# Sparse attention kernel: index queries in two buffers by parity, and a new order of the work of TensorE, ScalarE and VectorE

**Profiler page.** The page is one execution under the profiler, slowest core; times in us unless marked ns, Lnnn a source line. Parts: engine busy times, 40 slices in busy tenths (PEclk is TensorE's granted clock), DMA queues, the critical chain, the costliest instruction groups (busy, mean ns, idle before and its releaser), DMA issues. The chain is left out here.

```text
span 2587.3 us, 51829 instructions
## 1 busy us (share of the span) xinstructions
PE 2416.6 (93%) x14316; PEld 2028.0 (78%) x14316; DVE 1999.3 (77%) x8829; ACT 1731.8 (67%) x2267; POOL 1398.5 (54%) x914
## 2 busy tenths in 40 slices
PE   7999999999579999999999999999999987999999
PEld 5887878788457787888887878888777876888888
DVE  6777787777458888888888888888888884666665
ACT  5454554545278888888888888888888863334343
POOL 3223323232478888888888888888888850000000
PEclk9999999999889999999999999999999998999999
DMA  4347465665941111341112511114311111212121
GB/s 124 92 145 195 122 182 147 166 159 150 241 156 50 45 49 49 103 140 45 45 44 64 178 49 49 49 49 129 114 49 48 45 33 39 66 57 65 57 67 47
DMA packets 222991, 239.52 MB, mean 93 GB/s; under 512 B 34784, under 2 KB 167904, under 8 KB 222944
## 3 DMA queue, kind: packets, MB, share of 16 engines
q1 hardware_dynamic: 222944, 238.96, 32.9%
HBM read 142.30 MB, written 96.60 MB: 92 GB/s over the span
## 5 line engine op out<-in xcount | busy, mean ns | idle before, releaser
L1547 PE MATMUL zp<-ik,iq 128*128 128x512 f32 x2048 | 568.3, 405 | 93.8 <-DMA iq<-iq_scratch 66.5
L1661 ACT ACTIVATE relus<-zp 128x1024 f32<-128x1024 f32 x512 | 514.3, 1019 | 66.1 <-PE zp L1547 64.1
L1547 PEld LDWEIGHTS zp<-ik,iq 128*128 128x128 f32 x2048 | 360.9, 190 | 182.1 <-issue 83.4
L1819 DVE MAX8 cand<-sc 128x8 f32<-128x32 f32 x4096 | 401.7, 187 | 0.1
L1779 POOL TENSOR_TENSOR u<-u,relus 128x1024 f32<-128x1024 f32 x127 | 306.1, 2410 | 18.2
L1774 POOL TENSOR_TENSOR u<-u,relus 128x1024 f32<-128x1024 f32 x127 | 305.5, 2405 | 18.2
L1771 POOL TENSOR_TENSOR u<-u,tie 128x1024 f32<-128x1024 f32 x127 | 304.6, 2398 | 10.6
L1668 ACT ACTIVATE relus<-relus,iw 128x1024 f32<-128x1024 f32 x256 | 295.4, 1154 | 12.2
L1531 PE MATMUL op<-v,pTh 128*128 128x256 f32 x1024 | 300.4, 293 | 0.1
L1533 PE MATMUL op<-v,pTh 128*128 128x256 f32 x1024 | 287.7, 281 | 0.0
L1532 PE MATMUL op<-v,pTl 128*128 128x256 f32 x1024 | 287.5, 281 | 0.0
(11 more groups left out here) (212 smaller groups left out, 6576.8 us busy)
## 6 DMA issues: line engine op xcount, KB each, us to landing
iq<-iq_scratch SPq DMA_DIRECT2D x128, 256.0 KB, 3.8
qT<-qT_scratch SPq DMA_DIRECT2D x64, 256.0 KB, 2.7
kT<-kT_scratch SPq DMA_DIRECT2D x64, 256.0 KB, 4.0
v<-v_scratch SPq DMA_DIRECT2D x32, 512.0 KB, 5.9
xaa<-in_x SPq DMA_DIRECT2D x16, 512.0 KB, 3.5
xra<-in_x SPq DMA_DIRECT2D x16, 512.0 KB, 6.3
csa<-in_cs_t SPq DMA_DIRECT2D x16, 512.0 KB, 6.2
x_scratch<-xoa SPq DMA_DIRECT2D x16, 512.0 KB, 5.5
```

The lines of the kernel that those rows point to most:

```text
L1547: ins = pe.matmul(zp[:, n % 2, k * KN:(k + 1) * KN], iq[:, part, head, :], ik[:, keys], start=(part == 0), stop=(part == 1))
L1661: act.activation(relus[:, head, keys], zp[:, n % 2, :], ACT.Relu).then_inc(relu_set, 1)
L1819: n = step(dve.max(ranks[:, g, :], quads[:, g // (BLOCK // GRP), g % (BLOCK // GRP), :, :]))
```

**Old kernel.**

- median of 3 runs: 2588.49 us (2587.66 to 2588.99)
- the profiled execution, its own time: 2589.12 us
- its span in the trace: 2587.3 us
- granted TensorE clock, mean: 0.987
- TensorE matmul busy: 2416.6 us (93%)
- VectorE busy: 1999.3 us (77%)
- ScalarE busy: 1731.8 us (67%)
- GpSimd busy: 1398.5 us (54%)
- score matmuls, L1547, 2048 of them: 568.3 us busy, 93.8 us idle before them, 66.5 of it until the index queries landed
- load of the index queries, 128 transfers: 3.8 us from issue to landing

**Computes.**

```python
iq = (x @ w_iq.T + b_iq).reshape(B, S, IDX_HEADS, IDX_DIM)      # 4 heads of 64
ik = x @ w_ik.T + b_ik
iw = x @ w_iw.T + b_iw
head_scores = jax.nn.relu(jnp.einsum('bqhd,bkd->bhqk', iq, ik))
index_scores = jnp.einsum('bhqk,bqh->bqk', head_scores, iw)
_, top_idx = jax.lax.top_k(index_scores, 64)
...
attn_bias = jnp.where(mask, 0.0, -jnp.inf)
logits = jnp.einsum('bqd,bkd->bqk', Q, K) * scale + attn_bias
attn = jax.nn.softmax(logits, axis=-1)
attn_out = jnp.einsum('bqk,bkd->bqd', attn, V)
return attn_out @ w_o.T + b_o
```

**Modification.** The index queries get a second buffer, `iq_odd`, and a semaphore for each parity. The load for tile i+2 goes first in the loading queue's pass i and waits until the score units of tile i are done, where it waited for those of tile i+1. On TensorE the last two banks of logits of a tile move to the end of a pass, with the first two score units of the next tile straight behind them; logits bank 0, score units 3 and 6 change places with their neighbours. On ScalarE the last two relus and the weighting between them move over the border of a pass, their order against the other pieces being the same. On VectorE 52 instead of 48 of the 64 group maxima stand ahead of the first two masks, the third mask moves behind the first round of selection, two rounds move ahead of the maximum over the later ranks, and the last low part of the probabilities stands after 16 instead of 24 groups.

```diff
--- before.py
+++ after.py
@@ -99,7 +99,7 @@
         w.iq = sb(outer, nc, "iq", [P, 2, IH, P], FP32R)
         w.iw = sb(outer, nc, "iw", [P, 2, IH])
         w.ik_loaded = [sem(outer, nc, f"att_ik{half}_loaded") for half in range(2)]
-        w.iq_loaded = sem(outer, nc, "att_iq_loaded")
+        w.iq_loaded = [sem(outer, nc, f"att_iq{parity}_loaded") for parity in range(2)]
         w.iw_loaded = [sem(outer, nc, f"att_iw{parity}_loaded") for parity in range(2)]
         with ExitStack() as proj:
             w.wqkh = sb(proj, nc, "wqkh", [P, DC, 2 * D], FP32R)
@@ -372,7 +372,7 @@
                         for a in range(2):
                             sp.dma_start(f32(w.iq[a * ID:(a + 1) * ID, :, :, :]),
                                          d.iq[0:1, :, :, :, :].rearrange("t part d h q -> (t d) part h q")
-                                         ).then_inc(w.iq_loaded, 16)
+                                         ).then_inc(w.iq_loaded[0], 16)
                 for tile in range(2):
                     sp.dma_start(w.iw[:, tile, :], d.iw[:, tile:tile + 1, :].rearrange("p t h -> p (t h)")
                                  ).then_inc(w.iw_loaded[tile], 16)
@@ -1338,7 +1338,8 @@
 
         kT = buf("kT", [P, 2, DC, SEQ], FP32R)
         v = buf("v", [P, 2, TB, D], FP32R)
-        ik, iq = w.ik, w.iq
+        ik = w.ik
+        iq = [w.iq, buf("iq_odd", [P, 2, IH, P], FP32R)]
         qT = buf("qT", [P, 2, 2, DC, P], FP32R)
         iw = w.iw
         x1t = buf("x1t", [P, D])
@@ -1440,14 +1441,14 @@
                         sp.dma_start(f32(v[:, part, n * 4:(n + 1) * 4, :]),
                                      d.v[part, :, bass.ds(row, 4), :]).then_inc(v_loaded[n], 16)
 
-            def load_iq(i):
+            def load_iq(i, parity):
                 i = at(i)
-                if positive(i):
-                    sp.wait_ge(z_done, at(i * NU))
+                if not isinstance(i, int) or i > 1:
+                    sp.wait_ge(z_done, at((i - 1) * NU))
                 for a in range(2):
-                    sp.dma_start(f32(iq[a * ID:(a + 1) * ID, :, :, :]),
+                    sp.dma_start(f32(iq[parity][a * ID:(a + 1) * ID, :, :, :]),
                                  d.iq[bass.ds(i, 1), :, :, :, :].rearrange("t part d h q -> (t d) part h q")
-                                 ).then_inc(iq_loaded, 16)
+                                 ).then_inc(iq_loaded[parity], 16)
 
             def load_iw(i, parity):
                 i = at(i)
@@ -1477,13 +1478,12 @@
             def tile(i, b, j, parity, started=2, more=2, first=False, last=False):
 
                 if more > 1:
+                    load_iq(i + 2, parity)
                     load_iw(i + 2, parity)
                 if j == TB - 2 and not last:
                     load_ik(b + 1, 0)
                 if j == 1 and not first:
                     load_v(b, (0, 1))
-                if more > 1:
-                    load_iq(i + 2)
                 if j == TB - 2 and not last:
                     load_ik(b + 1, 1)
                 if j == 1 and not first:
@@ -1512,7 +1512,7 @@
 
             load_q(0, 0)
             load_k(0, (0, 1))
-            load_iq(1)
+            load_iq(1, 1)
             load_k(0, (2, 3))
             batch(0, first=True)
             with sp.Fori(1, BATCH - 1) as b:
@@ -1532,11 +1532,11 @@
                 pe.matmul(to, ll, rh, start=False, stop=False)
                 return pe.matmul(to, lh, rl, start=False, stop=stop)
 
-            def score_unit(i, n):
+            def score_unit(i, n, parity):
 
                 head, half = UNITS[n]
                 if n == 0:
-                    pe.wait_ge(iq_loaded, (i + 1) * 32)
+                    pe.wait_ge(iq_loaded[parity], (i // 2 + 1) * 32)
                 if n % (NU // 2) == 0:
                     pe.wait_ge(ik_loaded[half], (i // TB + 1) * 32)
                 if not isinstance(i, int) or i > 0 or n > 1:
@@ -1544,7 +1544,7 @@
                 for k in range(2):
                     keys = slice(half * HALF + k * KN, half * HALF + (k + 1) * KN)
                     for part in range(2):
-                        ins = pe.matmul(zp[:, n % 2, k * KN:(k + 1) * KN], iq[:, part, head, :], ik[:, keys],
+                        ins = pe.matmul(zp[:, n % 2, k * KN:(k + 1) * KN], iq[parity][:, part, head, :], ik[:, keys],
                                         start=(part == 0), stop=(part == 1))
                 ins.then_inc(z_done, 1)
 
@@ -1594,44 +1594,43 @@
 
             def tile(i, parity):
 
-                if live(i - 2):
-                    logits(i - 2, parity, (2,))
-                    logits(i - 2, parity, (3,))
+                if live(i + 1):
+                    score_unit(i + 1, 0, 1 - parity)
+                    score_unit(i + 1, 1, 1 - parity)
                 if live(i - 1):
                     logits(i - 1, 1 - parity, (0,))
-                if live(i + 1):
-                    score_unit(i + 1, 0)
-                    score_unit(i + 1, 1)
                 if live(i - 2):
                     transposes(i - 2, 0)
                 if live(i - 1):
                     logits(i - 1, 1 - parity, (1,))
                 if live(i + 1):
-                    score_unit(i + 1, 2)
+                    score_unit(i + 1, 2, 1 - parity)
                 if live(i - 2):
                     transposes(i - 2, 1)
+                if live(i + 1):
+                    score_unit(i + 1, 3, 1 - parity)
+                if live(i - 2):
                     values(i - 2, 0)
-                if live(i + 1):
-                    score_unit(i + 1, 3)
-                if live(i - 2):
                     transposes(i - 2, 2)
                 if live(i + 1):
-                    score_unit(i + 1, 4)
+                    score_unit(i + 1, 4, 1 - parity)
                 if live(i - 2):
                     values(i - 2, 1)
                     transposes(i - 2, 3)
                 if live(i + 1):
-                    score_unit(i + 1, 5)
+                    score_unit(i + 1, 5, 1 - parity)
+                    score_unit(i + 1, 6, 1 - parity)
                 if live(i - 2):
                     values(i - 2, 2)
-                if live(i + 1):
-                    score_unit(i + 1, 6)
                 if live(i - 1):
                     check(i - 1)
                 if live(i - 2):
                     values(i - 2, 3)
                 if live(i + 1):
-                    score_unit(i + 1, 7)
+                    score_unit(i + 1, 7, 1 - parity)
+                if live(i - 1):
+                    logits(i - 1, 1 - parity, (2,))
+                    logits(i - 1, 1 - parity, (3,))
 
             pe.wait_ge(const_set, 7)
             tile(-1, 1)
@@ -1698,10 +1697,6 @@
                 act.activation(redo[:], pt[0:1, 0:1], ACT.Sign, bias=due[0:1, :], scale=-1.0).then_inc(redo_set, 1)
 
             def tile(i, parity):
-                if live(i):
-                    relu(i, 6)
-                    weight(i, 1, 1, parity)
-                    relu(i, 7)
                 if live(i - 2):
                     exponentials(i - 2, parity)
                 if live(i + 1):
@@ -1730,6 +1725,9 @@
                 if live(i + 1):
                     relu(i + 1, 5)
                     weight(i + 1, 2, 1, 1 - parity)
+                    relu(i + 1, 6)
+                    weight(i + 1, 1, 1, 1 - parity)
+                    relu(i + 1, 7)
 
             act.wait_ge(const_set, 7)
             tile(-1, 1)
@@ -1924,35 +1922,33 @@
                 if live(i):
                     dve.wait_ge(s_set, 2 * i + 2)
                     dve.memset(dve_gate[:, NKN:NKN + 1], 0.0)
-                    groups = group_best(mine, range(0, 24))
+                    groups = group_best(mine, range(0, 16))
                 if live(i - 2):
                     low(i - 2, 3)
                 if live(i):
-                    groups = group_best(mine, range(24, 48))
+                    groups = group_best(mine, range(16, 52))
                 if live(i - 1):
                     checked(i - 1, sc[:, 1 - parity, :])
                     mask(i - 1, (0,))
                     mask(i - 1, (1,))
                 if live(i):
-                    groups = group_best(mine, range(48, 64))
-                if live(i - 1):
-                    mask(i - 1, (2,))
-                if live(i):
+                    groups = group_best(mine, range(52, 64))
                     n = round_best(0, groups)
                     n = round_taken(0, n)
                 if live(i - 1):
+                    mask(i - 1, (2,))
                     mask(i - 1, (3,))
                     negative_maximum(i - 1)
                 if live(i):
                     n = round_best(1, n)
                     n = round_taken(1, n)
+                    n = round_best(2, n)
+                    n = round_taken(2, n)
+                    n = round_best(3, n)
                     later = best_of_later_ranks(groups)
                 if live(i - 2):
```

(3 more changed lines are left out.)

**Estimate beforehand.** TensorE was taken to bound the attention stage. Removing its index-query wait gave at most 64 x 1.0 = 64 us; with a fifth off, 64 x 0.83 = 53 us, so 2588 - 53 = 2535 us, range 2517 to 2566 us.

**Outcome.** The kernel now needs 2.6% less time.

| | before | after |
|---|---|---|
| median, runs taken side by side | 2588.07 us | 2520.57 us (2519.64 to 2524.49) |
| ratio, 95% interval | | 0.9743 [0.973, 0.9755] |
| span in the trace | 2587.3 us | 2517.8 us |
| TensorE matmul busy, share | 2416.6 us (93%) | 2410.5 us (96%) |

The account below looks back on a forecast made before the run.

Parts of the forecast that it names:

- That the wait is one for the load's latency, and can be removed: TensorE's wait for the index queries, caused by the single buffer, 1.0 us a tile, goes with two buffers.
- The size a tile: Gain on TensorE in each of 64 tiles: a wait of 1.0 us, of which 0.83 us was counted, 53 us.
- the deduction: A fifth taken off the 64 us, since part should come back as waits among the other engines; 53 us left.
- The bound of 64 us: Most to be had from TensorE's waits for the index queries: 64 x 1.0 = 64 us, giving 2524 us.
- The tile's length: Time for a tile of 128 queries between 1200 and 1500 us: about 300 / 14 = 21.4 us.
- The "issue" wait at the check: TensorE's wait at the check between 1200 and 1500 us, read as 5.1 us in all.
- That the load is issued a whole tile earlier: With two buffers the index-query load is issued a whole tile earlier, so TensorE's wait of 1.0 us goes.
- That the new order keeps enough work between the logits and the transposes: On TensorE two score units (2.11 us) and one bank still cover mask, maximum and exponentials, as before.
- the feared loss: Later masks delay exponentials and logits banks; TensorE waits 1.2 us a tile, 2601 us; slower by over 0.2%: 0.08.

**Why the prediction was right.**

The forecast was 2535 us, with a range of 2517 to 2566 us; the kernel went from 2588.07 to 2520.57 us.

**The main cause.** Before the change TensorE, which bounds the attention stage, waited 14.0 / 14 = 1.0 us in every tile for the index queries, since their one buffer could be filled only after the last score unit of the tile before. A second buffer with the load issued earlier takes the wait away. With that alone, and the order of all engines untouched, the kernel took 2521.61 us, against 2520.57 us with the whole change; their ratios to the kernel before are 0.9748 [0.973, 0.9766] and 0.9743 [0.973, 0.9755]. The new order adds nothing that these runs can tell from zero; some 5 us could hide in them.

**That the wait is one for the load's latency, and can be removed: right.** Four more matmuls a tile put in front of that wait (0.92 us a tile, 59 us in all) raised the time of the kernel before by 0.15% only, and the wait fell from 57.7 to 3.5 us in all between 760 and 2100 us. So nothing but the load held TensorE there. From the issue of the load to the first matmul that uses it there were 4.8 us, and the three banks of logits in front of it kept TensorE busy for only 4.0 of them. Each tile's load is two transfers, issued one behind the other, and the profile lists each at 256.0 KB; so 512 KB are moved a tile, and not the 256 KB named ahead of the prediction. A transfer takes 3.8 us from issue to landing. The Trainium skill's page "DMA: Bandwidth & Descriptors", section "Anatomy of one DMA — SWDGE (gpsimd) path", says that a transfer on GpSimd's path has a fixed cost of about 2 us, most of it spent on confirming that the last byte has landed, besides the time of its bytes. By its formula 256 KB would take an estimated 2.6 us. These loads go by SyncE's queue instead, and the trace has 3.8 us for each of the two; a single load of 256 KB on the same queue, that of Q, has 2.7 us. The measured figures decide.

**The size a tile: the wait was read rightly, the deduction from it was not.** The sum was 64 tiles at 1.0 us, less a fifth for waits of the other engines that should appear. (The 0.83 us a tile that it used take off a sixth; a fifth would give 51 us and 2537.) Nothing came back: the tile, counted from the first exponentials to the last, went from 21.90 to 20.87 us, 1.03 us less. The other engines' waits were not a sign that they would hold TensorE up. In 300 us VectorE's wait for ScalarE shrank from 28.4 to 15.1 us when TensorE became quicker; ScalarE's wait for the maximum, the other one the deduction named, stayed (12.9 and 13.1 us), and cost TensorE's matmuls nothing. After the change TensorE has matmuls in flight in all of a stretch of 108 us. This term made 64 - 53 = 11 of the 14 us by which the forecast of 2535 us was too long; the rest is the next point.

**The bound of 64 us: wrong.** The prediction held that at most 64 us were to be had, 1.0 us a tile. The gain was 67.5 us in the medians and 69.5 us between the spans, of which the steady tiles gave 64.6 us. The bound left out the filling of the pipeline. Two waits for the index queries there were much longer, 4.94 and 3.85 us, the second of them with only one bank of logits ahead of it:

```profile
727.69 6.46 PE L1547 MATMUL zp<-ik,iq 128*128 128x512 f32 x16 [4.94 <-DMA iq<-iq_scratch]
745.58 2.74 PE L1547 MATMUL zp<-ik,iq 128*128 128x512 f32 x8 [3.85 <-DMA iq<-iq_scratch]
```

Without these 8.8 us the first exponentials start 5.0 us sooner; part of the rest turned into waits for ScalarE's relu, which rose from 5.6 to 10.6 us. The other traces agree: the first exponentials start at 764.1 to 766.2 us with one buffer and at 759.6 to 761.8 us with two. The page of the profile before the change had all waits together, 66.5 us, so that even the bound could have been read higher.

In the steady tiles the idle time understates a wait a little. Of the waits before the change 57.7 us in 60 lie behind 766 us, 0.96 us each, yet the tile shrank by 1.03 us. Logits matmuls follow each other by 0.23 us and overlap:

```profile
1316.17 0.39 PE L1532 MATMUL lp<-kT,qT 128*128 128x512 f32 x1
1316.40 0.40 PE L1533 MATMUL lp<-kT,qT 128*128 128x512 f32 x1
```

The first score matmul behind them starts at 1317.63, 1.23 us after the last of these, so that an estimated 1.23 - 0.23 = 1.0 us is lost where the row shows 0.84 us of idle time. In the whole kernel TensorE's busy time fell by 6.1 us and its idle time by 63.4 us, 69.5 us together.

The range reached down to 2517 us, 7 us beyond the bound of 2524, without a reason given; that the result, itself beyond the bound, lies in it owes something to luck.

Two readings were rough and did no harm. The tile's length was taken as 300 us by 14 waits = 21.4 us, where the first and last exponentials give 21.90 us; the sum doesn't use it. The "issue" wait at the check, 5.1 us in 300 us, is one of the weight loads: with the second buffer alone it is still 5.1 us, and the matmuls are in flight in all 300 us.

**That the load is issued a whole tile earlier: only in part.** The lead over the first score unit went from 4.8 to 13.6 us, that is 8.8 us and not 21 us more. The buffer is free long before: its last score unit ends at 1281.8 us, and the load is issued at 1291.55. It stands in SyncE's queue behind the loads and stores of the pass before, and the last of them wait for VectorE's finished output rows (69.1 us in 14 times between 1200 and 1500 us). Before the change 4.8 us from issue to first use were enough when TensorE stood waiting, so a lead of 13.6 us is ample, and the difference cost nothing.

**That the new order keeps enough work between the logits and the transposes: right, and the feared loss did not come.** The fear was that later masks would make TensorE wait 1.2 us a tile, for 2601 us. Something is lost where only VectorE has the new order: with the two buffers, and TensorE and ScalarE as before, the kernel took 2527.8 us, and the weight loads of the logits waited 7.8 instead of 3.0 us in 300 us for the masks. That is 6 us above the buffers alone, or 0.1 us a tile. With TensorE and ScalarE in the new order and VectorE as before it took 2524.28 us, not to be told from the buffers alone.

**What the order does without the buffer.** With the new order and one buffer the kernel took 2713.13 us, ratio 1.0486 [1.0464, 1.0508]. Logits bank 0 no longer stands in front of the score units, so the wait for the index queries grows from 1.0 to 2.5 us a tile. Beside 92.2 us of longer waits TensorE's busy time grew by 36.4 us with the same matmuls, for the most part at a lower clock, as the last section shows. The old order suited the single buffer, for its third bank of logits hid more of the load. So the second buffer makes the new order possible, and the gain is the buffer's.

**What to carry to other kernels.**

A wait of the bounding engine for a load, repeated in every pass, was worth its whole length here, once the buffer could be filled sooner, and the longer waits at the start of the pipeline came on top. Idle time of the engines that follow was no reason to take something off: their work in a pass stayed below the new pass. Ask how many pieces of work stand between the moment that the buffer is free and the first use: if moving one of them away makes the wait longer, the order was hiding a latency, and the second buffer has to come first. To tell latency from load on an engine, put a known amount of work into the gap: in the kernel before, 59 us of it cost 4 us; with the second buffer, 46 us.

**What the hardware showed that I had not expected.**

TensorE's clock fell in the kernel with the new order and one buffer. Its waits were about 2.5 us long, and two that follow each other end like this (start, us, instruction, idle before):

```profile
1298.59 3.41 PE L1547 MATMUL zp<-ik,iq 128*128 128x512 f32 x8 [2.51 <-DMA iq<-iq_scratch]
1323.26 2.11 PE L1547 MATMUL zp<-ik,iq 128*128 128x512 f32 x8 [2.43 <-DMA iq<-iq_scratch]
```

Behind the first wait the granted clock was 0.55 from 1298.5 to 1302 us, near the lower of the two levels (1.2 of 2.4 GHz), and the eight score matmuls took 3.41 us instead of 2.11; it was 1.00 again between 1304 and 1308. Behind the second it was 1.00 from 1324 to 1328. Such falls came again all through the stage: in stretches of 10 us the clock was under 1.00 near 1250, 1300, 1370, 1440, 1540, 1610, 1680 and 1750 us, about once in three tiles. A stretch of 24 us with a fall has 22.41 us of TensorE busy, one without has 21.00. For the 25 falls from 780 to 2250 us that makes an estimated 35 us, near the 36.4 us by which the busy time of the whole kernel grew. In the kernel before, where each wait is about 1.0 us, no stretch of 10 us from 780 to 2060 us is under 1.00. The Trainium skill's page "TensorE: Matmul & The Clock Gate", section "What's actually happening", says that the gate is set by how busy the engine has been recently; the fall behind the first wait agrees with that. Of two waits of nearly the same length only one was followed by a fall. The same section says that the monitor runs freely and doesn't start anew with the kernel, by which equal waits may end differently; no run here tests that.
